# A transformer layer with biased, masked attention: mask conversions in lots, q and k through three PSUM banks, first scores amid the last projection group, and a re-ordered end stretch

### Which function is being tuned?

```python
emb = jax.nn.silu(_sin_emb(timestep)) @ W_ada + b_ada
scale, shift = jnp.split(emb[:, None, :], 2, axis=-1)
x = _ln(src) * (1.0 + scale) + shift
q = (x @ Wq + bq).reshape(B, S, N_HEAD, HEAD_DIM).transpose(0, 2, 1, 3)   # k, v likewise
scores = jnp.einsum('bhqd,bhkd->bhqk', q / math.sqrt(HEAD_DIM), k) + attention_bias
scores = jnp.where(src_mask, -jnp.inf, scores.astype(jnp.float32))
probs = jax.nn.softmax(scores, axis=-1).astype(v.dtype)
ctx = jnp.einsum('bhqk,bhkd->bhqd', probs, v)
x = x + (ctx.transpose(0, 2, 1, 3).reshape(B, S, D) @ Wo + bo)
h = _ln(x) * g2 + beta2
return x + _gelu2(h @ W1 + b1) @ W2 + b2        # _gelu2(x) = x * sigmoid(1.702 x)
```

### What does the change do?

At the start: ScalarE converts the mask tiles in lots behind each of the four projection groups (4, 4, 5 and 3 tiles) and not one by one among its q and k copies. The q and k projections rotate through three PSUM banks and not two. VectorE makes the third parts of the first three groups, GpSimd those of the last group only, among its first mask additions, for which it waits tile by tile and not for all eight tiles. The sums `x1_b_o` are stored behind the parts of the group before, and the third behind the loads of the first stacks. The first score tile of head 0, its shift and its exponentials run amid the last group.

At the end: ScalarE normalises the first group before it copies the third context group, does two sigmoids before the second group's transposed copies, and other work of the stretch moves with them, with other PSUM banks and halves of `unsplit` to allow it. The output is stored in eight pieces and not in four.

```diff
-MASKS_BESIDE = -(-B * S // P // (B * NG - 1))
+QK_BANKS = (2, 3, 6)
+MASKS_BEHIND = (0, 4, 8, 13, 16)
...
+        def wait_third(engine, m):
+            by_pool = m // QK == B * NG - 1
+            engine.wait_ge(part3_ready[by_pool], (m % QK if by_pool else m) + 1)
...  # sync
             for k in range(B * NG):
                 b, g = divmod(k, NG)
-                if k + 1 < B * NG:
-                    store_x1(k + 1)
+                if 0 < k < NG:
+                    store_x1(k)
                 if k == NG:
                     for s in range(2):
                         for n in range(QK):
                             sp.wait_ge(parts_saved[s][n], stored_parts(NG // 2))
                     load_stacks(sp, 0, 0)
+                    store_x1(NG)
                 if k == NG + 1:
+                    store_x1(NG + 1)
                     load_stacks(sp, 1, 1)
...  # scalar
-                    act.activation(qk_parts[k % 2][:, n, 0, :], banks[:, 2 + n % 2, :], ACT.Identity,
+                    act.activation(qk_parts[k % 2][:, n, 0, :], banks[:, QK_BANKS[(QK * k + n) % len(QK_BANKS)], :], ACT.Identity,
                                    bias=b_qk(n)).then_inc(part1_ready, 1)
                     if n > 0:
                         second_part(k, n - 1)
-                    convert_mask(MASKS_BESIDE * k + n, MASKS_BESIDE * k + n + 1)
+                    if k == B * NG - 1 and n == 2:
+                        exponentials(act, 0, 0, 0)
...
-                convert_mask(MASKS_BESIDE * k + QK, MASKS_BESIDE * (k + 1))
+                convert_mask(MASKS_BEHIND[k], MASKS_BEHIND[k + 1])
...  # vector
-                    if b == 0 and n > 0:
+                    if k < B * NG - 1 and n > 0:
                         third_part(k, n - 1)
...
+                    if k == B * NG - 1 and n == 1:
+                        shift(dve, 0, 0, 0)
...  # tensor
                     last.then_inc(qk_ready, 1)
+                    if k == B * NG - 1 and n == 1:
+                        scores(pe, 0, 0, 0, 0)
                 if k + 1 < B * NG:
                     transpose_x1(k + 1)
-                    project_v(pe, k)
+                project_v(pe, k)
...  # gpsimd
-            pool.wait_ge(mask_done, T)
-            for m in range(QK * NG, QK * NG * B):
-                k, n = divmod(m, QK)
-                pool.wait_ge(part2_ready, m + 1)
-                pool.tensor_tensor(qk_parts[k % 2][:, n, 2, :], residue[m % RESIDUES],
-                                   qk_parts[k % 2][:, n, 1, :], ALU.subtract).then_inc(part3_ready[1], 1)
-                if m - QK * NG < len(POOL_MASKED):
-                    mask(0, POOL_MASKED[m - QK * NG])
+            k = B * NG - 1
+            for i, t in enumerate(POOL_MASKED):
+                pool.wait_ge(mask_done, t + 1)
+                mask(0, t)
+                n = i - (len(POOL_MASKED) - 1 - QK)
+                if 0 <= n < QK:
+                    pool.wait_ge(part2_ready, QK * k + n + 1)
+                    pool.tensor_tensor(qk_parts[k % 2][:, n, 2, :], residue[(QK * k + n) % RESIDUES],
+                                       qk_parts[k % 2][:, n, 1, :], ALU.subtract).then_inc(part3_ready[1], 1)
...  # end stretch: sync
-                    sp.wait_ge(y_ready, 2 + 2 * NG * b + 2 * g + 2)
-                    sp.dma_start(out[b, g * GN:(g + 1) * GN, :].rearrange("(c p) d -> p c d", p=P),
-                                 of_batch(x2, b, g * GT, GT)).then_inc(stored, 16)
+                    for i in range(2):
+                        sp.wait_ge(y_ready, 2 + 2 * NG * b + 2 * g + i + 1)
+                        first = g * GT + 2 * i
+                        sp.dma_start(out[b, first * P:(first + 2) * P, :].rearrange("(c p) d -> p c d", p=P),
+                                     of_batch(x2, b, first, 2)).then_inc(stored, 16)
...  # end stretch: scalar
             deviation_x2(0)
+            normalise_x2(0)
             copy_ctxT(2)
-            normalise_x2(0)
             copy_hT(0)
+            deviation_x2(1)
             copy_ctxT(3)
-            deviation_x2(1)
-            act.activation(sig[:, 0, 0:1], ident[:, 0:1], ACT.Sigmoid)
             normalise_x2(1)
+            act.activation(warm[:, 0:1], ident[:, 0:1], ACT.Sigmoid)
+            act.wait_ge(b_1s_ready, 1)
+            sigmoid(0, 0)
+            sigmoid(0, 1)
             copy_hT(1)
-            act.wait_ge(b_1s_ready, 1)
-            activate(0)
+            high_part(0, 0)
+            activate(0, 2)
...  # end stretch: vector
-            split_ctxT(2)
             for i in range(2):
                 add_proj(1, i)
+            split_ctxT(2)
             variance_x2(1)
             split_hT(0)
             shift_x2(1)
             split_ctxT(3)
+            gate(0, 0, (), end=2)
             split_hT(1)
             dve.wait_ge(hT_split, DC * NG)
-            gate(0, 0, (3, 6))
+            gate(0, 0, (3, 6), first=2)
...  # end stretch: tensor
-            pe.wait_ge(ctxT_lo_ready, DC * 3)
+            pe.wait_ge(x2_ready, 4 + 2)
             transpose_xn(0)
             project(2)
             pe.wait_ge(w_1_split, 1)
             up(0, 0, range(2))
-            pe.wait_ge(x2_ready, 4 + 2 * NG)
+            pe.wait_ge(hT_saved, DC)
             transpose_xn(1)
```

More of the change, by code:

```diff
@@ L91, in sem @@
             return ctx.enter_context(nc.semaphore(name))
[L93 to L99, removed]
         def as_row(name, n):
@@ L196, in layer_kernel @@
         part1_ready, residue_ready, part2_ready = sem("part1_ready"), sem("residue_ready"), sem("part2_ready")
-        part3_ready = [sem(f"part3_ready{b}") for b in range(B)]
+        part3_ready = [sem(f"part3_ready_{engine}") for engine in ("dve", "pool")]
         parts_saved = [[sem(f"parts_saved{s}_{n}") for n in range(QK)] for s in range(2)]
@@ L203, in layer_kernel @@
         shifted = sem("shifted")
+        masked = sem("masked")
+        scores_ready = sem("scores_ready")
+        probs_ready = sem("probs_ready")
         pt_ready = [sem(f"pt_ready{i}") for i in range(2)]
@@ L268, in save_v, with wait_apart, scores, shift @@
                     ALU.add).then_inc(v_saved, 1)
+        def wait_apart(engine, *waits):
+            targets = [(semaphore, engine.to_reg(value)) for semaphore, value in waits]
+            engine.wait_ge(consts_in, 16 * len(const_loads))
+            for semaphore, register in targets:
+                engine.wait_ge(semaphore, register)
+        def scores(pe, u, parity, t, b):
+            s = 2 * (t % 2)
+            if t == 0:
+                pe.wait_ge(stacks_in[parity], STACK_LOADS * (u // 2) + STACK_LOADS)
+            pe.wait_ge(shifted, T * u + t + 1)
+            if t in PE_MASKED:
+                for c in range(S // 512):
+                    nc.tensor.matmul(banks[:, s + c, :], ident_bf[:, :],
+                                     neg_mask[:, b, t, c * 512:(c + 1) * 512], start=True, stop=False)
+            for c in range(S // 512):
+                last = nc.tensor.matmul(banks[:, s + c, :], q_st[:, parity, t * P:(t + 1) * P],
+                                        k_st[:, parity, c * 512:(c + 1) * 512],
+                                        start=t not in PE_MASKED, stop=True)
+            last.then_inc(scores_ready, 1)
+        def shift(dve, u, parity, t):
+            s = 2 * (t % 2)
+            if t in PE_MASKED:
+                in_ring = (bias_in[t], 16 * u + 16)
+            else:
+                in_ring = (masked, len(POOL_MASKED) * u + POOL_MASKED.index(t) + 1)
+            wait_apart(dve, (scores_ready, T * u + t + 1), in_ring)
+            nc.vector.tensor_tensor_reduce(
+                out=ring[:, t, :], in0=banks[:, s:s + 2, :].rearrange("p b n -> p (b n)"),
+                in1=ring[:, t, :], scale=-1.0, scalar=NO_KEY, op0=ALU.add, op1=ALU.min,
+                accum_out=neg_max[:, parity, t:t + 1]).then_inc(shifted, 1)
+        def exponentials(act, u, parity, t):
+            act.wait_ge(shifted, LEAD + T * u + t + 1)
+            act.activation(ring[:, t, :], ring[:, t, :], ACT.Exp, scale=-1.0,
+                           bias=neg_max[:, parity, t:t + 1]).then_inc(probs_ready, 1)
         block = ctx.enter_context(nc.Block())
@@ L418, in step @@
                 dve.wait_ge(dve_step, steps[0])
[L420 removed]
+            dve.sem_inc(residue_ready, len(QK_BANKS))
             dve.sem_inc(v_saved, 2)
@@ L522, in _ @@
                     if m >= RESIDUES:
-                        b_free, n_free = divmod(m - RESIDUES, QK * NG)
-                        dve.wait_ge(part3_ready[b_free], n_free + 1)
-                    nc.vector.scalar_tensor_tensor(residue[m % RESIDUES], banks[:, 2 + n % 2, :], b_qk(n),
+                        wait_third(dve, m - RESIDUES)
+                    nc.vector.scalar_tensor_tensor(residue[m % RESIDUES], banks[:, QK_BANKS[m % len(QK_BANKS)], :], b_qk(n),
                                                    qk_parts[k % 2][:, n, 0, :], ALU.add, ALU.subtract)\
```

(84 more changed lines are left out.)

13 lines of the change are left out of this document (6 added, 7 removed).

### What did one profiled run look like?

One profiled execution on the slowest core, in us unless ns is written; L12 is line 12 of the kernel. 1 busy time (PEld: TensorE's weight loads), 2 busy tenths in 40 slices (PEclk: granted clock), 3 DMA queues, 4 the chain that ended last, 5 costly groups with the idle time before them and its releaser, 6 DMA issues.

```text
span 703.1 us, 17491 instructions
## 1 busy us (share of the span) xinstructions
PE 674.9 (96%) x5670; PEld 470.6 (67%) x5670; DVE 548.3 (78%) x1007; ACT 576.9 (82%) x826; POOL 556.7 (79%) x288
## 2 busy tenths in 40 slices
PE   6978999999999999999999999999999998899997
PEld 2534656666666666666666666666666667689897
DVE  7985878888888888888888888888888876575431
ACT  3867889899889999899889999899889986877650
POOL 0428989999989999988999998899999945283590
PEclk9999999999999999999999999999999999999999
DMA  8995798998898999888988889988988850000001
GB/s 257 348 351 177 265 340 298 287 313 305 296 297 292 295 301 298 299 310 300 306 286 295 301 290 284 327 301 299 302 289 293 303 185 1 1 1 31 31 0 61
DMA packets 68876, 172.58 MB, mean 245 GB/s; under 512 B 9264, under 2 KB 26928, under 8 KB 68848
## 3 DMA queue, kind: packets, MB, share of 16 engines
q1 hardware_dynamic: 66976, 165.65, 70.8%
q10 hardware_dynamic: 1152, 4.19, 1.6%
q0 software_dynamic: 720, 2.37, 1.0%
HBM read 161.69 MB, written 10.49 MB: 245 GB/s over the span
## 4 chain that ended last, share of the span: by engine, by line
PE 64%; POOL 15%; DVE 7%; issue 6%; DMA 4%; ACT 3%; DVEq 0%; POOLq 0%; SPq 0%; ACTq 0%
PE banks L840 23%; POOL ring L699 12%; PE banks L829 12%; PE banks L853 11%; PE banks L1254 7%; PE banks L1240 5%; DVE big L756 3%; DMA x_dram<-x_b_o 2%; PE banks L826 2%; DVE ring L738 1%; POOL x_b_o L713 1%; PE banks L1217 1%; DMA ring<-in_bias 1%; PE banks L639 1%; POOL big L719 1%
## 5 line engine op out<-in xcount | busy, mean ns | idle before, releaser
L699 POOL TENSOR_TENSOR ring<-ring,neg_mask 128x1024 f32<-128x1024 f32 x224 | 472.4, 2148 | 31.7 <-DMA ring<-in_bias 31.7
L738 DVE CUSTOM_DVE_ANT_0 ring<-banks,ring 128x1024 f32<-128x1024 f32 x256 | 312.4, 1221 | 68.2 <-issue 54.6
L780 ACT ACTIVATE ring<-ring,neg_max 128x1024 f32<-128x1024 f32 x256 | 294.9, 1152 | 38.4 <-DVE neg_max L738 31.2
L840 PEld LDWEIGHTS banks<-ident,ring 128*128 128x128 f32 x2048 | 236.1, 140 | 66.2 <-DVE big L756 16.1
L840 PE MATMUL banks<-ident,ring 128*128 128x128 f32 x2048 | 268.4, 274 | 4.1 <-DVE big L756 1.4
L801 ACT ACTIVATE big<-banks 128x512 f32<-128x512 f32 x320 | 181.6, 588 | 11.5 <-PE banks L840 11.5
L829 PE MATMUL banks<-k_st,q_st 128*128 128x512 bf16 x512 | 153.3, 381 | 2.6 <-DVE big L525 1.9
L853 PE MATMUL banks<-big,v_st 128*32 128x256 f32 x2048 | 136.4, 385 | 0.0
L756 DVE COPY big<-banks 128x512 f32<-128x512 f32 x192 | 131.0, 682 | 2.1 <-PE banks L840 2.0
L853 PEld LDWEIGHTS banks<-big,v_st 128*32 128x32 f32 x2048 | 53.7, 109 | 43.5 <-issue 21.0
L829 PEld LDWEIGHTS banks<-k_st,q_st 128*128 128x128 bf16 x512 | 42.5, 98 | 50.6 <-DVE neg_max L738 30.5
(11 more groups left out here) (127 smaller groups left out, 550.6 us busy)
## 6 DMA issues: line engine op xcount, KB each, us to landing
ring<-in_bias SPq DMA_DIRECT2D x248, 512.0 KB, 4.8
q_st<-q_parts SPq DMA_DIRECT2D x64, 96.0 KB, 3.9
ring<-in_bias ACTq DMA_DIRECT2D x8, 512.0 KB, 6.8
k_st<-k_parts SPq DMA_DIRECT2D x64, 64.0 KB, 3.7
k_st<-k_parts SPq DMA_DIRECT2D x32, 96.0 KB, 3.6
ctx_all<-in_x SPq DMA_DIRECT2D x2, 1024.0 KB, 6.9
big<-in_mask SPq DMA_DIRECT2D x2, 1024.0 KB, 12.5
w<-in_W POOLq DMA_DIRECT2D x2, 1024.0 KB, 8.9
```

The lines of the kernel that those rows point to most:

```text
L699: pool.tensor_tensor(ring[:, t, :], ring[:, t, :], neg_mask[:, bass.ds(u // H, 1), t, :].rearrange("p o k -> p (o k)"), ALU.add).then_inc( ...
L738: nc.vector.tensor_tensor_reduce(out=ring[:, t, :], in0=banks[:, s:s + 2, :].rearrange("p b n -> p (b n)"), in1=ring[:, t, :], scale=-1.0, ...
L780: act.activation(ring[:, t, :], ring[:, t, :], ACT.Exp, scale=-1.0, bias=neg_max[:, parity, t:t + 1]).then_inc(probs_ready, 1)
L840: last = nc.tensor.transpose(banks[:, pt_bank(half, t), k * P:(k + 1) * P], ring[:, t, kt * P:(kt + 1) * P], ident[:, :])
```

### How fast was the old version?

| what | before |
|---|---|
| time, median of 3 runs | 705.39 us (704.84 to 705.51) |
| the profiled execution | 704.94 us, span 703.1 us |
| granted clock of TensorE | 1.0 of full speed |
| busy: TensorE, ScalarE, GpSimd, VectorE | 674.9 (96%), 576.9 (82%), 556.7 (79%), 548.3 us (78%) |
| chain that ended last, by engine | PE 64%, POOL 15%, DVE 7%, issue 6%, DMA 4%, ACT 3% |
| mask additions on GpSimd | 224, 2148 ns each |
| mask conversions on ScalarE | 16, 1051 ns each |
| DMA share, 20 to 50 us | 0.94 to 1.05 |

### Faster or slower?

The kernel needs nearly the same time, 0.31% less.

The changed kernel takes 703.17 us (median of 20 runs), the kernel before 705.37 us (20 runs): ratio 0.9969, 95% interval 0.9956 to 0.9982, so it is about 2.2 us faster. The prediction was 697.0 us with a range of 692.0 to 703.0 us; the measured time lies just above it. The profiled execution took 703.7 us and has a span of 701.9 us.

The account below looks back on a forecast made before the run. GpSimd's mask additions and TensorE were taken to run at nearly equal pace from head 0 to about 184 us, then TensorE alone. Gains of 5, 2.8 and 0.7 us sum to 8.5 us: 697.0 us, range 692.0 to 703.0.

Parts of the forecast that it names:

- The forecast for the end: At the kernel's end: 2.8 of 5.6 us of TensorE idle time back, and the last store about 0.7 us shorter.
- 2.8 us of TensorE's idle time: End stretch: moving ScalarE's third context copy behind the normalisation returns 2.8 of 5.6 us of TensorE idle time.
- 0.7 us of the last store: After the last addition: half as many bytes make the last store about 0.7 us shorter.
- The forecast for the start: Before and around head 0: 5 us gained, allowing for GpSimd's own start perhaps being no sooner.
- its first term: Projection groups: ScalarE's 4.68 us mask wait goes and three banks loosen the loop; head 0 about 6 us sooner.
- The strongest way to a slower time: Start: later third copy and earlier stores delay GpSimd's first masks 6 us; with 3.5 us back at the end, 708 us.
- The step from head 0 to the heads that follow: From head 0 on: what the start loses or gains reaches the end of the kernel almost whole.

### Why was the prediction wrong at the start and right at the end?

**The main cause.** The change made the kernel 2.2 us faster (ratio 0.9969, 0.9956 to 0.9982). With the end stretch alone the kernel was 3.1 us faster than before (ratio 0.9956, 0.9939 to 0.9974), with the start alone 1.1 us slower (1.0016, 1.0006 to 1.0026). The end brought the gain, and the start took a third of it back, mainly by the lots of mask conversions: with one conversion behind each copy in place of the lots, and all else as changed, the kernel was 2.4 us faster than the changed one (ratio to before 0.9935, 0.9922 to 0.9948). Against the end stretch alone that is about 1.5 us faster, within intervals that overlap, so without the lots the start may gain a little, but nothing like the 5 us counted on.

**The forecast for the end held.** It was 3.5 us: 2.8 us of TensorE's idle time and 0.7 us of the last store. The time from the last head's first transposes to the end of the span fell by 3.2 us (138.95 to 135.73 us), and every kernel with the new end shows it within 0.1 us. Two terms inside were a little off. Idle time from 590 to 620 us fell by 3.6 us, not 2.8, and 1.11 us came back. The profile names no releaser for this wait; by the program, the fourth group's projected sums moved into the banks that the first down products write, so these wait for the last of the sums. VectorE starts the last addition at 627.82 us, and the down products start at 628.60 us. Behind the last output addition 0.8 us was saved (from its start 4.20 us to the end before, 3.42 us after).

**The forecast for the start failed at its first term.** It counted 5 us of gain, and with the new start alone the kernel was 1.1 us slower. It took ScalarE's wait of 4.68 us for the second batch's mask, in the second group, as time on the path, and with the looser three banks expected head 0 to come 6 us sooner. In the profiled executions head 0 came 1.0 us later (75.74 against 74.74 us). The wait did vanish, but the next thing on ScalarE that mattered, the copy of the third group's transposed input, started at 46.64 us, before at 46.60 us. What took the place of the wait, step by step:

- In ScalarE's program the lot of four conversions behind the first group stands ahead of the second group's first copy, and held it by 2.0 us (35.13 against 33.15 us), and VectorE, which needs that copy before it goes on to normalise the third group, was later by as much.
- VectorE's next pass, 0.29 us before, now fell beside a GpSimd sum and took 2.46 us. Before, the same sum had met another VectorE operation and cost it 1.4 us (2.05 us, 0.67 elsewhere); the difference is 0.8 us. The third group's transposes came 2.8 us later: 2.0 and 0.8. The Trainium skill (page "SBUF — State Buffer", section "SBUF: two separate sides") says that some of VectorE's operations and GpSimd's share a pair of ports as a lock that is held for a whole instruction; the trace agrees, as the stretched pass ends just behind GpSimd's sum (39.91 and 39.76 us).
- TensorE had nothing else to do. It was through the second group's matmuls by 38.6 us, stood idle for 6.0 us, and the granted clock fell to half (1.2 GHz). The transposes took 1.97 us for 1.09, the v projection 4.43 us for 3.62. The Trainium skill (page "TensorE: Matmul & The Clock Gate", section "What's actually happening") says that the array's clock is gated by how busy it has been, at full or half rate; these rows agree. Kept busy there by 26 further matmuls, TensorE stayed at full clock, and the kernel was 1.6 us faster than the changed one (ratio to before 0.9946, 0.9932 to 0.9959, just overlapping 0.9956 to 0.9982); in its profiled execution, however, GpSimd's sum also began 1.8 us sooner, and VectorE's pass beside it took 0.78 us. And the low clock does not set the two kernels apart: the profiled execution of the kernel before, at full clock throughout, is an exception. Of 34 further runs of that kernel only four had a mean granted clock of 1.0, and with the end stretch alone changed, so with the old start, the v projection took 5.30 us and head 0 came at 75.43 us. How much of the loss is the clock's is not shown.
- Before, the v projection of the second group ran from 42.79 to 46.41 us, while ScalarE first waited for the mask and then caught up, so it cost nothing. Afterwards it stood, slowed, ahead of the third group's first q matmuls (50.67 us against 47.33). With one conversion behind each copy the copy of the third group's transposed input did start 2.4 us sooner than before (44.22 us), and yet these q matmuls began at 49.38 us, behind a v projection of 5.69 us.
- The lot of five before the last group, 4.83 us, was followed by a table load, and that group's first copy came at 67.57 us, before at 61.93 us. With one conversion behind each copy it came at 63.68 us.

**What the change was meant to bring there did come.** From the last group's first copy to head 0's first transposes 8.2 us passed, before 12.8 us. It was spent on being 5.6 us late at that copy.

**The strongest way to a slower time, as the prediction named it, occurred in part, and no cost of it shows.** GpSimd's first mask addition came 4.6 us later (63.52 against 58.90 us; 6 us had been feared). But in the trace no VectorE pass of head 0 waits for GpSimd; the first that does starts at 96.06 us. And GpSimd itself then waited 2.61 us for a bias tile (until 98.49 us), a wait that a sooner start would only have lengthened. No run tried a sooner start by itself.

**The step from head 0 to the heads that follow was too simple.** The prediction carried a sooner head 0 through almost whole. Head 1's bias can be asked for only as head 0 frees its tiles, and the last group's stores and the stacks of head 2 go out in the same stretch; from about 80 to 104 us the transfers are busy nearly all the time. So with TensorE kept busy head 0 came 1.79 us sooner and head 2 only 0.69 us. When the last group's 1.6 MB of stores were taken out of that stretch as well, head 2 came 2.28 us sooner still, with head 0 in the same place (73.92 and 73.95 us); the stores in their new place then cost more at heads 3 and 4, and the median was 706.2 us. One thing stays open: with one conversion behind each copy head 0 started at 73.90 us and head 2 at 104.64 us with the stores in their old place, and GpSimd's wait for the bias there was 0.52 us, not 3.15; why that execution differs from the one with TensorE kept busy was not settled, so that the stores are the cause is not shown.

### What carries over to other kernels?

A wait on an engine is worth its length only if what follows it starts sooner, so compare the first shared operation behind the wait, and ask what other engines did under its cover. Work put in lots between stages stands in front of the next stage's first operation on that engine; one piece behind each operation fills waits that are there anyway. In a stage that starts on freed buffers, look also at the stores that are still to go beside the first loads; here that they set the pace is likely, not shown. And look at the clock of several executions before a low clock in one profile is put down to the change.

### What did the runs show of the hardware that was not expected?

- In the middle of the kernel TensorE's granted clock fell from 2.4 to 1.2 GHz behind idle times of 6.0 us (the changed kernel), 5.0 us (one conversion behind each copy) and 2.3 us (the end stretch alone changed); behind 1.6 us in the profiled execution of the kernel before it did not. What followed ran at the low rate until the clock rose again: eight float32 transposes up to 1.97 us for 1.09, sixteen float32 matmuls of the v projection 4.43 to 5.69 us for 3.62. Over the 20 runs of the changed kernel the four with a mean granted clock of 0.998 took 702.4 us (median), the four with 0.993 705.5 us. In 17 runs of the kernel before on one chip the three with 1.0 took 705.0 us, the five with 0.994 706.7 us. That the clock alone makes these differences is not shown.
- A VectorE pass of 0.29 us took 2.46 us beside one GpSimd addition of 2.34 us.
- The bias load of 512 KB that took 4.7 us from issue to landing in the median took 9.35 us in the busy stretch near 92 us (on the chain of waits of the changed kernel).
